# Graph attention kernel: one-hots of the destinations compared on VectorE from a broadcast row, edge records stored by partition, node features awaited later

**Profile.** The page is one execution under the profiler, slowest core; times in us unless marked ns, Lnnn a source line. Parts: engine busy times, 40 slices in busy tenths (PEclk is TensorE's granted clock), DMA queues, the critical chain, the costliest instruction groups (busy, mean ns, idle before and its releaser), DMA issues. The chain is left out here.

```text
span 6410.5 us, 107139 instructions
## 1 busy us (share of the span) xinstructions
PE 5069.7 (79%) x25172; PEld 3747.6 (58%) x25173; DVE 3568.5 (56%) x11709; ACT 1545.0 (24%) x4849; POOL 2787.8 (43%) x2834
## 2 busy tenths in 40 slices
PE   6999389999949999758785777657774995566699
PEld 3666267777737777545553555445552664555477
DVE  7565457777651111448785777757778664244311
ACT  0333147777722222410001000100000333100222
POOL 0777235555200000067763777277750772576000
PEclk9999869999959999677776776767775555555699
DMA  2000222222100000244442444244430003111000
GB/s 68 6 6 6 28 60 71 72 72 72 41 14 7 13 13 7 96 129 122 129 107 81 129 128 121 58 128 126 128 86 5 1 1 68 29 34 27 14 14 20
DMA packets 302819, 374.40 MB, mean 58 GB/s; under 512 B 167486, under 2 KB 235380, under 8 KB 295796
## 3 DMA queue, kind: packets, MB, share of 16 engines
q0 software_dynamic: 118912, 244.83, 15.3%
q1 hardware_dynamic: 183668, 127.01, 6.7%
HBM read 322.01 MB, written 49.62 MB: 58 GB/s over the span
## 5 line engine op out<-in xcount | busy, mean ns | idle before, releaser
L1423 POOL DMA_INDIRECT att_ring<-gat_table,att_idx x1344 | 1355.3, 1008 | 1551.6 <-ACT att_idx L1432 1143.0
L1660 PE MATMUL att_sum_ps<-att_ring,att_pick 128*128 128x260 f32 x2688 | 980.3, 527 | 214.8 <-DVE att_ring L1551 210.7
L1660 PEld LDWEIGHTS att_sum_ps<-att_ring,att_pick 128*128 128x128 f32 x2688 | 666.0, 260 | 407.5 <-DVE gats_acc L1560 177.6
L1560 DVE TENSOR_TENSOR gats_acc<-gats_acc,att_sum_ps 128x260 f32 x1344 | 563.2, 419 | 113.5 <-PE att_sum_ps L1660 89.8
L819 POOL DMA_INDIRECT eqe_got<-table,eqe_idx x448 | 423.8, 946 | 395.5 <-ACT eqe_idx L895 283.3
L1551 DVE TENSOR_TENSOR att_ring<-att_ring 128x256 f32<-128x256 f32 x1344 | 561.4, 418 | 1.3
L902 ACT ACTIVATE eqe_spick<-eqe_pick,recs_rec 128x128 f32<-128x128 f32 x1792 | 546.2, 388 | 44.9 <-PE eqe_sum_ps L957 44.9
L1207 PE MATMUL moee_h_ps<-moe_xnT,moee_w 128*128 128x320 f32 x1920 | 531.1, 436 | 19.8 <-DMA moee_w<-in_L_ffn_W 15.1
L1222 PE MATMUL moee_y_ps<-moee_w,moee_h 128*128 128x256 f32 x2400 | 525.8, 379 | 0.0
L1222 PEld LDWEIGHTS moee_y_ps<-moee_w,moee_h 128*128 128x128 f32 x2400 | 456.0, 190 | 67.1
L528 POOL DMA_INDIRECT gnn_sorted<-sortg_rec_out,sortg_place_i x420 | 410.1, 977 | 148.1 <-issue 119.0
(11 more groups left out here) (515 smaller groups left out, 7843.5 us busy)
## 6 DMA issues: line engine op xcount, KB each, us to landing
att_od<-oht_dst SPq DMA_DIRECT2D x42, 1024.0 KB
att_ring<-gat_table,att_idx POOLq DMA_INDIRECT x1344, 2.8
oht_dst<-ohtg_oh SPq DMA_DIRECT2D x112, 128.0 KB, 1.7
moee_w<-in_L_ffn_W SPq DMA_DIRECT2D x24, 512.0 KB, 4.6
oht_dst<-ohtr_oh SPq DMA_DIRECT2D x80, 128.0 KB, 1.7
attr_od<-oht_dst SPq DMA_DIRECT2D x10, 1024.0 KB
gat_table<-gatn_row SPq DMA_DIRECT2D x75, 130.0 KB, 1.9
eqe_got<-table,eqe_idx POOLq DMA_INDIRECT x448
```

The lines of the kernel that those rows point to most:

```text
L1423: nc.gpsimd.indirect_dma_start(ring[:, k * F:(k + 1) * F], None, table, bass.IndirectOffsetOnAxis(ap=idx[h][:, q * G + t:q * G + t + 1], a ...
L1560: nc.vector.tensor_tensor(dst, dst, sum_ps[t][:, 0:F], ALU.add).then_inc(added, 1)
L1660: nc.tensor.matmul(sum_ps[t][:, 0:F], pick[q % 2][:, t * P:(t + 1) * P], half[h][:, k], start=True, stop=True).then_inc(summed, 1)
```

**Starting point.**

| what | value |
|---|---|
| time, median of 3 runs | 6411.93 us (6411.74 to 6413.86) |
| profiled execution, its own time | 6412.26 us |
| its span | 6410.5 us |
| busy: TensorE, VectorE, GpSimd, ScalarE | 5069.7, 3568.5, 2787.8, 1545.0 us |
| granted TensorE clock, mean | 0.781 of full speed |
| gathers of the three graph attention layers, GpSimd (L1423) | 1344 of 1008 ns |
| gathers of the router's attention, GpSimd (L1423) | 320 of 987 ns; idle before them 252.7 us, of which 155.5 us after ScalarE's first index copy |
| loads of one-hots (`att_od`, `attr_od`) | 42 and 10, of 1024 KB each |
| load of 3,360 KB of unsorted records at the start (`sortg_rec`) | VectorE waits 13.13 us for it |
| load of the node features (`all_x`, 3,072 KB) | VectorE stands 14.18 us between 4.42 and 18.60 us |

**Task.**

```python
e = leaky_relu(s_src[src] + s_dst[dst], 0.2)          # one score per edge and head
m = segment_max(e, dst)
ex = exp(e - m[dst])
alpha = ex / segment_sum(ex, dst)[dst]
out = segment_sum(h[src] * alpha[:, :, None], dst)    # 4 heads x 64 features (router: 4 x 4)
```

**Patch.**

`turned_one_hots` and its DRAM matrix are gone. `prepare_edges` writes instead one row with the destination's place in its block for every edge (`low_row`); `attend` loads 8 KB of that row per chunk, broadcast to all 128 partitions, and VectorE compares it in place with the partition's number (`mark`), two chunks ahead, into one of two buffers. The sorted records are stored so that a partition's records are contiguous in DRAM, which takes three more small operations on VectorE in each step of the sort; they are loaded in 4 DMAs instead of 14 (10 in the router). The wait for the node features moves from the start to after `prepare_edges`.

```diff
@@ sort_edges
-                        nc.vector.tensor_tensor(place_i[s][:, :], place[s % 2][:, 0:g], place[s % 2][:, g:2 * g],
-                                                ALU.add).then_inc(placed, 1)
+                        nc.vector.tensor_tensor(slot[:, 0:g], place[s % 2][:, 0:g], place[s % 2][:, g:2 * g],
+                                                ALU.add).then_inc(split, 1)
+                        dve.wait_ge(split, u * 3 + 1)
+                        nc.vector.tensor_scalar(slot[:, g:2 * g], slot[:, 0:g], 7, None,
+                                                ALU.arith_shift_right).then_inc(split, 1)
+                        dve.wait_ge(split, u * 3 + 2)
+                        nc.vector.scalar_tensor_tensor(within[:, :], slot[:, g:2 * g], -float(P), slot[:, 0:g],
+                                                       ALU.mult, ALU.add).then_inc(split, 1)
+                        dve.wait_ge(split, u * 3 + 3)
+                        nc.vector.scalar_tensor_tensor(place_i[s][:, :], within[:, :], float(KT), slot[:, g:2 * g],
+                                                       ALU.mult, ALU.add).then_inc(placed, 1)
@@ prepare_edges
-                by_tile = rec_dram.rearrange("(k r) w -> r k w", r=P)
-                for k in range(0, KT, 8 * G):
-                    n = min(8 * G, KT - k)
-                    sp.dma_start(E.rec3[:, k:k + n, :], by_tile[:, k:k + n, :]).then_inc(got, 16)
-                sp.dma_start(first[:, :].unsqueeze(2), by_tile[0:1, :, 1:2], allow_slow_non_contiguous=True).then_inc(ends, 16)
-                sp.dma_start(last[:, :].unsqueeze(2), by_tile[P - 1:P, :, 1:2],
+                by_row = rec_dram.rearrange("(r k) w -> r k w", r=P)
+                for k in range(0, KT, KT // parts):
+                    sp.dma_start(E.rec3[:, k:k + KT // parts, :], by_row[:, k:k + KT // parts, :]).then_inc(got, 16)
+                sp.dma_start(last[:, :].unsqueeze(2), by_row[P - 1:P, :, 1:2],
                              allow_slow_non_contiguous=True).then_inc(ends, 16)
+                sp.wait_ge(lowed, 1)
+                sp.dma_start(low_dram[0:1, 0:KT * P].rearrange("o (c t e) -> (o t) c e", c=NC, t=CHUNK),
+                             low_t[0:CHUNK, :].rearrange("p (c e) -> p c e", c=NC)).then_inc(lows, 16)
+                sp.wait_ge(lows, 16)
...
@@ attend
                 def step(c, h, i):
-                    after(sp, looked, c)
-                    sp.dma_start(od[:, :], oht[:, ds(c * (CHUNK * P), CHUNK * P)]).then_inc(came, 16)
+                    after(sp, looked, c - 1)
+                    sp.dma_start(od[h][:, :], low_row[0, ds(c * (CHUNK * P), CHUNK * P)].partition_broadcast(P)
+                                 ).then_inc(came[h], 16)
...
+                def mark(c, h, i):
+
+                    dve.wait_ge(came[h], i * 16 + 16)
+                    nc.vector.tensor_scalar(od[h][:, :], od[h][:, :], C.part[:, :], None,
+                                            ALU.is_equal).then_inc(marked, 1)
...
                         elif q == SOFT + 2 and more:
                             soft_shift(c + 1)
+                        elif q == SOFT + 3 and there(c + 2, NC):
+                            mark(c + 2, h, i + 1)
...
+                mark(0, 0, 0)
+                mark(1, 1, 0)
                 soft_score(0, 0, 0)
...
@@ load_nodes
-                sp.wait_ge(got, 32)
@@ program
-                    prepare_edges(nc, C, E, "g", gnn_sorted, rec)
+                    prepare_edges(nc, C, E, "g", gnn_sorted, rec, low_row)
+                    nodes_loaded(nc, x_got)
...
-                        turned_one_hots(nc, C, "g", E, [(E.low_b, oht_dst)])
...
-                    prepare_edges(nc, C, E, "r", route_sorted, rec)
-                    turned_one_hots(nc, C, "r", E, [(E.low_b, oht_dst)])
-                    router(nc, C, U, a, E, block_of, xn, route_table, oht_dst, gates)
+                    prepare_edges(nc, C, E, "r", route_sorted, rec, low_row)
+                    router(nc, C, U, a, E, block_of, xn, route_table, low_row, gates)
```

More of the change, by code:

```diff
@@ L398, in sort_edges @@
         place_i = [L.sb(f"place_i{s}", [P, g], I32) for s in range(RING)]
+        slot = L.sb("slot", [P, 2 * g], I32)
+        within = L.sb("within", [P, g])
+        split = L.sem("split")
         rec_out = [L.sb(f"rec_out{s}", [P, g * W]) for s in range(RING)]
@@ L554, in __init__ @@
         self.low = S.sb(f"{tag}low", [P, KT])
-        self.low_b = S.sb(f"{tag}low_b", [P, KT], BF16)
         self.cut = S.sb(f"{tag}cut", [P, self.chunks * P], BF16)
@@ L566, in __init__, with prepare_edges @@
         self.rec3 = None
-def prepare_edges(nc, C, E, tag, rec_dram, rec):
+def prepare_edges(nc, C, E, tag, rec_dram, rec, low_dram):
     KT, W, NC = E.plan.out, E.plan.width, E.chunks
@@ L579, in prepare_edges @@
         b_f = L.sb("b_f", [P, KT])
-        dst_s = L.sb("dst_s", [P, NC * P])
-        unlike = L.sb("unlike", [P, NC * P])
-        first = L.sb("first", [1, KT])
+        wide = L.sb("wide", [P, NC * P], BF16)
+        low_t = L.sb("low_t", [P, NC * P], BF16)
+        unlike = L.sb("unlike", [P, NC * P], BF16)
         last = L.sb("last", [1, KT])
-        dst_ps = L.ps("dst_ps", [P, -(-NC // G) * 512])
-        got, ends, chain, turned, laid = (L.sem(n) for n in ("got", "ends", "chain", "turned", "laid"))
-        n_got = 16 * -(-KT // (8 * G))
+        low_ps = L.ps("low_ps", [P, 2048], BF16)
+        got, ends, chain, turned, laid, lowed, lows = (
+            L.sem(n) for n in ("got", "ends", "chain", "turned", "laid", "lowed", "lows"))
+        parts = 4
+        n_got = 16 * parts
         with nc.Block() as block:
@@ L601, in _ @@
                 for c in range(NC):
-                    mm = nc.tensor.transpose(dst_ps[:, c * P:(c + 1) * P], unlike[:, c * P:(c + 1) * P], C.ident[:, :])
+                    mm = nc.tensor.transpose(low_ps[:, c * P:(c + 1) * P], wide[:, c * P:(c + 1) * P], C.ident_b[:, :])
                 mm.then_inc(turned, 1)
@@ L608, in _ @@
                 dve.wait_ge(got, n_got)
[L609 to L612, removed]
                 nc.vector.tensor_copy(E.src[:, :], E.rec3[:, :, 0])
@@ L618, in _ @@
                 link(nc.vector.tensor_tensor(E.low[:, :], E.low[:, :], b_f[:, :], ALU.add))
-                nc.vector.tensor_copy(E.low_b[:, :], E.low[:, :])
+                nc.vector.tensor_copy(
+                    wide[:, :].rearrange("p (c h t) -> p c h t", h=4, t=CHUNK),
+                    E.low[:, :].rearrange("p (c t) -> p c t", t=CHUNK).unsqueeze(2).to_broadcast([P, NC, 4, CHUNK])
+                ).then_inc(laid, 1)
                 dve.wait_ge(turned, 1)
-                link(nc.vector.tensor_copy(dst_s[:, :], dst_ps[:, 0:NC * P]))
-                d3 = dst_s[:, :].rearrange("p (c e) -> p c e", c=NC)
+                link(nc.vector.tensor_copy(low_t[:, :], low_ps[:, 0:NC * P]))
+                dve.sem_inc(lowed, 1)
+                d3 = low_t[:, :].rearrange("p (c e) -> p c e", c=NC)
                 u3 = unlike[:, :].rearrange("p (c e) -> p c e", c=NC)
@@ L633, in _ @@
                     link(nc.vector.tensor_scalar(out[:, :], unlike[:, :], FAR, None, ALU.mult))
-                dve.wait_ge(ends, 32)
+                dve.wait_ge(ends, 16)
                 nc.vector.memset(E.carry_on[:, :], FAR)
@@ L637, in _ @@
                 link(nc.vector.memset(E.joins[:, :], FAR))
-                nc.vector.tensor_tensor(E.joins[:, 1:KT], first[:, 1:KT], last[:, 0:KT - 1], ALU.not_equal)
-                link(nc.vector.tensor_tensor(E.whole[:, :], first[:, :], last[:, :], ALU.not_equal))
+                first = E.rec3[0:1, :, 1]
+                nc.vector.tensor_tensor(E.joins[:, 1:KT], first[:, 1:], last[:, 0:KT - 1], ALU.not_equal)
+                link(nc.vector.tensor_tensor(E.whole[:, :], first, last[:, :], ALU.not_equal))
                 nc.vector.tensor_scalar(E.joins[:, 1:KT], E.joins[:, 1:KT], FAR, None, ALU.mult)
@@ L1270, in _ @@
                                     ALU.mult, ALU.add).then_inc(added, 1)
[L1273 to L1335, removed]
@@ L1356, in run_chunks, with attend @@
     step(chunks - 1, 1, chunks // 2 - 1)
-def attend(nc, C, tag, E, block_of, table, hd, dst3, acc, oht):
+def attend(nc, C, tag, E, block_of, table, hd, dst3, acc, low_row):
     NC, F = E.chunks, 4 * hd + 4
@@ L1366, in attend @@
         idx = [L.sb(f"idx{h}", [P, CHUNK], I32) for h in range(2)]
-        od = L.sb("od", [P, CHUNK * P], BF16)
+        od = [L.sb(f"od{h}", [P, CHUNK * P], BF16) for h in range(2)]
         pick = [L.sb(f"pick{s}", [P, G * P]) for s in range(2)]
@@ L1386, in attend @@
         f_ps = L.ps("f_ps", [P, 512])
-        idxed, came, looked, scored, turned, peaked, ended, carried, spreaded = (
-            L.sem(n) for n in ("idxed", "came", "looked", "scored", "turned", "peaked", "ended", "carried",
+        came = L.sems("came", 2)
+        idxed, marked, looked, scored, turned, peaked, ended, carried, spreaded = (
```

(39 more changed lines are left out.)

**Estimate beforehand.** In attention GpSimd's gathers were taken to set the pace, 42 us a chunk. The terms -140 - 87 + 8 - 5 + 5 + 15 = -204 us gave 6208 us, range 6160 to 6270.

**Outcome.** Run time went down by 2.4%.

The changed kernel takes 6267.96 us (median of 4 runs, 6258.59 to 6274.06), the kernel before in the same comparison 6412.9 us: a ratio of 0.9763, with a 95% interval from 0.9751 to 0.9776. The two medians are 144.9 us apart; the profiled executions have spans of 6272.2 and 6410.5 us, 138.3 us apart. The forecast of faster held.

What follows compares the result with a forecast made beforehand.

Steps and rivals of the forecast that it cites:

- the separate pass that wrote the one-hots: Before the attention stages, graph and router: removing the pass saves 130 us plus an estimated 10 us for start, stores and barriers.
- The load of the records: Sorted records, graph and router: long contiguous pieces cut VectorE's 63.6 and 43.4 us to 16 and 4 us, gaining 87 us.
- the store of the row and a longer chain ahead of the masks: Ahead of the transposes: storing the row and a longer chain give back about 8 us of the gain.
- The sort: Three added VectorE operations, 0.6 us a step over 140 steps, mostly vanish in the 1.5 us wait for TensorE; 5 us allowed.
- The late wait for the features: At the start: waiting later for the features gains only about 5 us, since records the sort needs first queue behind them.
- The compare in attention: Attention, 52 chunks: about 2.2 us of VectorE per chunk, mostly absorbed by its slack while GpSimd sets the pace; 15 us allowed.
- The route to slower that was named: VectorE and gathers both stop for each compare, sort operations all show: 385 us against 224 gained, 6570 us; chance of slower 0.03.

**Why the prediction was right in sign and range, and 60 us too low.**

**The main cause of the gain.** Two pieces of serial work went away, as forecast: the separate pass that wrote the one-hots, and much of the load of the sorted records. The pass had been put at 140 us in all. Between the equivariant layer's last gather and the first gather of attention the kernel now needs 78.7 us less, where that pass of the graph was priced at 75.4 us and its ends. Nearly all of this lies between VectorE's last operation of the mixture of experts and its first of the attention layer, 27.1 us instead of 103.6. Ahead of the router's attention it needs 82.2 us less, of which 43.4 - 19.0 = 24.4 us is a shorter wait for records, so 57.8 us are the pass, priced at 54.3 us and its ends. Together 136.5 us.

**The load of the records: mis-sized, 58 instead of 87 us.** Storing a partition's sorted records contiguously and loading them in 4 DMAs, instead of 14 and 10, shortened VectorE's waits for them from 63.6 to 29.8 us and from 43.4 to 19.0 us; no run separates the two. The loads themselves came close to their estimates of 16 and 4 us: 12.0 us from the first issue at 690.1 us to VectorE's start at 702.1 us, and 3.4 us from 5287.1 to 5290.5 us. The failing step was the term they were taken from: the waits of 63.6 and 43.4 us were counted as load. Before the change the first loads were issued at 694.0 us and 5348.2 us, 46.4 and 28.2 us before VectorE went on; the other 17.2 and 15.2 us were the end of the sort, which stays. In the kernel before, by tile (durations, then first and last start):

```profile
L593 SPq DMA_DIRECT2D recs_rec<-gnn_sorted x14: 370/2959/3089, 694.0 to 730.3; - x14
L593 SPq DMA_DIRECT2D routes_rec<-route_sorted x10: 377/2310/3237, 5348.2 to 5368.2; - x10
```

The 8 us put down as given back by the store of the row and a longer chain ahead of the masks do not show: from the graph's sort to its first gather the kernel needs 36.1 us less, a little more than the 33.8 us of the wait.

**The sort: right.** Three more small operations per step, of 187, 162 and 162 ns, left the length of the sorts as it was (542.3 and 542.9 us, 372.0 and 372.6 us). They went into VectorE's wait for TensorE, which fell from 210.1 to 125.2 us.

**The late wait for the features: right.** The node features are awaited after the preparation of the edges instead of at the start. The first scatter came 4.5 us earlier; 5 were forecast.

**The compare in attention: the step that failed.** It was argued that GpSimd's gathers set the pace at 42 us a chunk, that VectorE had slack, and that the slack would therefore absorb most of the compare, with 15 us left. The first two steps hold: with the compare cut to 8 columns and 1.28 us per chunk of a one-input reduction put ahead of it, 53.8 us of VectorE's time, the three layers took 1770.1 us against 1771.8 us with the 8-column compare alone. The conclusion fails, because the compare was not only time on VectorE: it slowed GpSimd, the engine that sets the pace. The gathers went from 1008 to 1049 ns, and the layers grew from 1764.0 to 1818.8 us; 44.1 us of this is the excess, over 0.95 us each, of the gathers that a compare met. The compare of 4,096 bf16 columns against one number per partition ran in 1.278 us, quicker than the 2.2 us forecast, and 47.0 us of that growth went when it was cut to 8 columns. The same fast operation without use, on other data and ahead of the 8-column compare, cost the layers 27.0 us over the reduction of equal length (medians of the kernels: 6261.96 and 6226.3 us). The full compare as an operation on two tensors, 2.285 us long, cost them 60.1 us over the 8-column compare (6286.27 and 6225.73 us), and a two-tensor operation of 1.284 us ahead of the 8-column compare 6.9 us (6239.76 and 6225.73 us).

The Trainium skill, "SBUF — State Buffer", section "Who interferes with whom", says that VectorE's second pair of SBUF ports is the one GpSimd works through, that a one-source copy or scalar operation in a two-port mode and a GpSimd instruction shut each other out for the whole instruction, that an operation with two SBUF inputs gets in the way only of a GpSimd instruction that reads SBUF, and that a reduction does not. The traces agree in kind: the fast form stretched a gather already under way to 1.62 us, the two-tensor form left such a gather at 0.95 us and stretched one that began 0.20 us into it to 1.90 us, and the reduction left one that began during it at 0.95 us. The shutting out went one way only here: the fast compare kept its 1.28 us also where a gather had begun 0.22 us before it, and the gather waited. The page also reports a two-tensor operation that did not stall DMAs issued by GpSimd; here, where each gather takes its row numbers from an SBUF tile, one did hold gathers, and 1.90 us against 0.95 is what counts for this kernel.

**The sum.** Forecast -204 us; by the profiled spans -138.3. The 15 us allowed for the compares were for the three layers and the router's attention, which grew by 54.8 + 2.8 = 57.6 us. So of the 66 us between, the compares explain 57.6 - 15 = 43 us and the record loads 87 - 58 = 29 us; everything else together gave 6 us back. The two misses lie on the same side and together are more than the 62 us between the forecast and the end of its range; that the time still fell 2 us inside is luck. The route to slower that was named, both engines stopping for each compare and the sort showing, was half there: GpSimd did stop, at 54.8 / 42 = 1.3 us a chunk and not at the 4.4 us that was priced for both, while the sort's operations did not show.

**What to carry to other kernels.**

Slack on an engine is a price for time on that engine only. Before work is moved into it, look at what the pacing engine shares with it: beside gathers issued by GpSimd, 1.28 us of a one-input reduction on VectorE cost nothing, while 1.28 us of a fast one-source compare made the gathers that it met 0.77 us longer (32.5 / 42) where 0.05 us were free behind it, and 1.05 us (44.1 / 42) where two-tensor operations followed at once. And a wait that ends on a DMA is not the DMA's length: read the issue time of the load before you price a better one.

**What was not expected of the hardware.**

Operations on two SBUF tensors had been holding up the gathers all along. In the kernel with the compare cut to 8 columns and a reduction ahead of it, one gather took 1.71 us. It began 0.13 us into a two-tensor operation of 0.69 us, which another one follows without a gap, and it ended 0.82 us after the end of the second:

```profile
3492.91 0.69 DVE L1508 TENSOR_TENSOR att_pick<-all_ramp,gnn_glow 128x512 f32<-128x512 f32 x1
3493.04 1.71 POOL L1378 DMA_INDIRECT att_ring<-gat_table,att_idx  x1 [0.30 <-issue]
3493.51 0.42 DVE L1516 TENSOR_TENSOR att_ring<-att_ring 128x256 f32<-128x256 f32 x1
```

The first of these operations stands in the kernel before as well, 336 times in the three layers. There the 156 gathers that began during one took 1.25 us on average, and the 982 that did not meet one 0.97 us. All gathers of the three layers together took 81.9 us more than 0.95 us each, in a kernel whose gathers set the pace.

And the halt depends on when a gather begins. With a two-tensor operation of 1.28 us ahead of the 8-column compare, a gather under way was not held, one that began 0.20 us into the operation took 1.90 us, and one that began 1.02 us into it 1.07 us, so that both ended 0.8 us after its end. The 42 of them held gathers by 21.7 us in sum, yet the layers grew by 6.9 us only: the gathers elsewhere ran over by 71.2 us, against 88.5 us with the 8-column compare alone, and why is not shown. With the full compare as a two-tensor operation of 2.285 us, a gather that began 0.20 us into it took 2.90 us and one that began 1.02 us into it 2.08 us; these 42 held gathers by 70.4 us, and the layers grew by 60.1 us. That the beginnings make this difference was read from the timelines, not isolated by a run.
